# 512-column weight products, node halves from PSUM and an earlier gate transfer in a four-layer GNN kernel

### What is the reference?

```python
def _rgcn(x, W_rel, W_root, bias, src, dst, etype):
    xr = jnp.einsum('ni,rio->rno', x, W_rel)
    out = x @ W_root + bias
    for r in range(3):                     # mean of xr[r, src] over edges of relation r
        out = out + s / jnp.maximum(c, 1.0)[:, None]
    return out
def _gate(h, q, Wg, bg, Wq, bq):
    hg = jnp.einsum('bnf,gf->bng', h3, Wg[:, :F])
    qg = jnp.einsum('blf,gf->blg', q, Wg[:, F:]) + bg
    attn = jax.nn.sigmoid(hg[:, :, None, :] + qg[:, None, :, :])
    qi = jnp.einsum('bnlf,blf->bnf', attn, q)
    alpha = jax.nn.sigmoid(h3 @ Wq[:, :F].T + qi @ Wq[:, F:].T + bq)
    return alpha * jnp.tanh(qi) + (1.0 - alpha) * h3
...
h = relu(_rgcn(h, ...1)); h = _gate(h, ...); h = relu(_rgcn(h, ...2)); h = _gate(h, ...)
x = x + h                                  # L0
x = x + gat2(elu(gat1(norm_relu(x))))      # L1, then L2
x = x + gcn(norm_relu(x))                  # L3
```

### Which lines change?

A block of the query projection, the relation weights, the gate's node part and the first products of L1, L2 and L3 now holds 512 columns at half depth, and two such blocks make one 512-column result per row tile, in a whole PSUM bank (an odd last block keeps 256 columns). The gate's bias is added to the query projection by VectorE instead of being ScalarE's bias in the sigmoid. The root product comes before the messages of its tile. The halves of the node features are made one tile at a time, the high half by ScalarE and the low half by VectorE from a copy in PSUM. The gate's first rows are issued after weight block HG+4, and blocks HG+5 and HG+6 after them. L2's scores are multiplied and reduced in one VectorE instruction. The diff is cut to its core; G1A, G2A and GCN call `wide` in the same way, and PSUM banks are renumbered to suit.

```diff
+        def piece(e, rest, bank):
+            c0 = e // 2 * 512
+            if e == rest:
+                return slice(0, NT), slice(c0, c0 + 256), src_natural(bank)
+            return slice(e % 2, e % 2 + 1), slice(c0, c0 + 512), ps[:, bank, :].unsqueeze(1)
+        def g2a_bank(e):
+            return (4, 5, 2, 3)[e % 4]
+        def piece_wait(eng, i0, n0, e, rest):
+            if e % 2 == 0 and e != rest:
+                eng.wait_ge(S("nat_mm"), n0 + e // 2 + 1)
+            else:
+                eng.wait_ge(S("w_used"), i0 + e + 1)
...
+            sp.dma_start(inv[:, :, :].rearrange("p r n -> p (r n)"), ins["bgrow"].partition_broadcast(P)).then_inc(S("ld_bg"), 16)
...
-                weights(done, HG[g] + 3 + RAW)
+                weights(done, HG[g] + 5)
                 done = HG[g] + 3 + RAW
-                sp.wait_ge(S("qg_lo"), 3)
+                sp.wait_ge(S("w_used"), ROOT[g] + 3)
                 qg_rows(0, 0, S("lhs_q"))
-                for j in range(3):
-                    sp.wait_ge(S("hg_lo"), 3 * g + j + 1)
-                    hg_rows(0, 0, slice(j * 256, (j + 1) * 256), S(f"lhs_c{j}"))
+                for j, (n, cols) in enumerate(((1, slice(0, 512)), (3, slice(512, 768)))):
+                    sp.wait_ge(S("hg_lo"), 3 * g + n)
+                    hg_rows(0, 0, cols, S(f"lhs_c{j}"))
+                weights(HG[g] + 5, done)
...
+            def wide(i, part, bank, a, fresh=None, tiles=NT):
+                w_wait(i)
+                wb = wblock(i, KT // 2, 512)
+                terms = [(t, kt) for t in range(tiles) for kt in range(3 * part, 3 * part + 3)]
                 if fresh:
-                    pairs.sort(key=lambda p: (p[1] // 2, p))
-                for n, (t, kt) in enumerate(pairs):
-                    if fresh and n % 4 == 0:
-                        pe.wait_ge(S(fresh[0]), fresh[1] + n // 4 + 1)
-                    m = mm3(pe, ps[:, bank, t * 256:(t + 1) * 256],
-                            tuple(h[:, kt, t * P:(t + 1) * P] for h in a), tuple(q[:, kt, :] for q in wb),
-                            n == 0 or (kt == 0 and not fresh), kt == KT - 1, skip_group_check=bool(fresh))
+                    terms.sort(key=lambda p: (p[1] // 2, p))
+                seen = part
+                for t, kt in terms:
+                    if fresh and kt // 2 >= seen:
+                        seen = kt // 2 + 1
+                        pe.wait_ge(S(fresh[0]), fresh[1] + seen * (fresh[2] if len(fresh) > 2 else 1))
+                    m = mm3(pe, ps[:, bank + t, :], tuple(h[:, kt, t * P:(t + 1) * P] for h in a),
+                            tuple(q[:, kt % 3, :] for q in wb), kt == 0, kt == KT - 1)
+                    if kt == KT - 1 and t < tiles - 1:
+                        m.then_inc(S("nat_mm"), 1)
...
+                if j < 2:
+                    wide(QG + j, j, 0, (qTH, qTL), tiles=QT)
...
-                    if j >= 4:
-                        pe.wait_ge(S("rel_lo"), 9 * g + j - 3)
-                    natural(REL[g] + j, rel_bank(g, j), ht, ("hn_lo", 0) if g and j == 0 else None)
-                pe.wait_ge(S("rel_lo"), 9 * (g + 1))
+                        pe.wait_ge(S("qg_lo"), (4, 5)[j // 2])
+                    if j >= 4 and j % 2 == 0:
+                        pe.wait_ge(S("rel_lo"), 9 * g + j - (2 if j < 8 else 3))
+                    if j < 8:
+                        wide(REL[g] + j, j % 2, (j // 2 + 1 - g) % 2 * 2, ht, ("hn_lo", 0) if g and j < 2 else None)
+                    else:
+                        natural(REL[g] + j, 2 - 2 * g, ht)
+                pe.wait_ge(S("rel_lo"), 9 * (g + 1) - 1)
                 for j in range(3):
                     i = ROOT[g] + j
                     w_wait(i)
@@ -523,21 +560,24 @@
                     for o in range(2):
                         ot = 2 * j + o
                         if ot >= 4:
-                            pe.wait_ge(S("root_sum"), KT * g + ot - 3)
+                            pe.wait_ge(S("h2_lo"), KT * g + ot - 3)
                         dst = banks(root_bank(ot), 2)
+                        for kt in range(KT):
+                            mm3(pe, dst[:, R * N:(R + 1) * N], tuple(q[:, kt, o * P:(o + 1) * P] for q in wb),
+                                tuple(h[:, kt, :] for h in ht), kt == 0, kt == KT - 1)
+                        if ot == 0:
+                            pe.wait_ge(S("rel_lo"), 9 * (g + 1))
                         for r in range(R):
                             for st in range(NT):
                                 c0 = r * D + ot * P
                                 for k, xr in enumerate((xrH, xrL)):
-                                    pe.matmul(dst[:, r * N:(r + 1) * N], xr[:, st, c0:c0 + P], cr[:, st, r, :],
-                                              start=st == 0 and k == 0, stop=st == NT - 1 and k == 1)
-                        for kt in range(KT):
-                            m = mm3(pe, dst[:, R * N:(R + 1) * N], tuple(q[:, kt, o * P:(o + 1) * P] for q in wb),
-                                    tuple(h[:, kt, :] for h in ht), kt == 0, kt == KT - 1)
+                                    m = pe.matmul(dst[:, r * N:(r + 1) * N], xr[:, st, c0:c0 + P], cr[:, st, r, :],
+                                                  start=st == 0 and k == 0, stop=st == NT - 1 and k == 1)
                         m.then_inc(S("root_mm" if o == 0 else "w_used"), 1)
-                pe.wait_ge(S("h2_ready"), 3 * g + 2)
-                for j in range(3):
-                    natural(HG[g] + j, 4 + j, (h2H, h2L), None if j else ("h2_ready", 3 * g))
+                pe.wait_ge(S("h2_lo"), KT * g + 3)
+                for j in range(2):
+                    wide(HG[g] + j, j, 4, (h2H, h2L), ("h2_lo", KT * g, 2))
+                natural(HG[g] + 2, 6, (h2H, h2L))
...
+            act.wait_ge(S("w_used"), QG + 1)
+            split_hi(QG + 3)
+            for rt in range(QT):
+                if rt == QT - 1:
+                    act.wait_ge(S("w_used"), QG + 2)
+                    split_hi(QG + 4)
+                act.wait_ge(S("qg_sum"), rt + 1)
+                act.copy(qgH[:, rt, 0:512], ps[:, rt, :]).then_inc(S("qg_hi"), 1)
...
-                        act.activation(h32[:, ot, :], upd[:, o, :], ACT.Relu,
-                                       bias=bcol[:, KT * g + ot:KT * g + ot + 1]).then_inc(S("root_h"), 1)
+                        b1 = bcol[:, KT * g + ot:KT * g + ot + 1]
+                        act.activation(h2H[:, ot, :], upd[:, o, :], ACT.Relu, bias=b1)
+                        act.activation(ps[:, root_bank(ot), 0:N], upd[:, o, :], ACT.Relu, bias=b1)\
+                           .then_inc(S("root_relu"), 1)
+                        act.activation(h32[:, ot, :], upd[:, o, :], ACT.Relu, bias=b1).then_inc(S("root_h"), 1)
                     split_hi(ROOT[g] + j + 3)
                 table(ACT.Sigmoid)
                 for j in range(3):
-                    act.wait_ge(S("w_used"), HG[g] + j + 1)
-                    act.copy(hgH[:, :, j * 256:(j + 1) * 256],
-                             ps[:, 4 + j, :].rearrange("p (t w) -> p t w", t=NT)).then_inc(S("hg_hi"), 1)
-                    split_hi(HG[g] + j + 3)
+                    if j == 0:
+                        act.wait_ge(S("w_used"), HG[g] + 1)
+                        split_hi(HG[g] + 3)
+                    piece_wait(act, HG[g], NAT_HG[g], j, 2)
+                    t, cs, src = piece(j, 2, 4 + j)
+                    act.copy(hgH[:, t, cs], src).then_inc(S("hg_hi"), 1)
+                    if j:
+                        split_hi(HG[g] + j + 3)
...
-                        act.activation(z, z, ACT.Sigmoid, bias=bcol[:, 12 + ft:13 + ft]).then_inc(S("sig_ready"), 1)
+                        act.activation(z, z, ACT.Sigmoid).then_inc(S("sig_ready"), 1)
...
+            def gate_bias(rt):
+                if rt < QT - 1:
+                    dve.wait_ge(S("nat_mm"), NAT_QG + rt + 1)
+                else:
+                    dve.wait_ge(S("w_used"), QG + 2)
+                dve.tensor_tensor(ps[:, rt, :], ps[:, rt, :], bg[:, 0:512], ALU.add).then_inc(S("qg_sum"), 1)
...
-            def node_split(g, j):
-                dve.wait_ge(S("root_h"), KT * g + 2 * j + 2)
-                o = slice(2 * j, 2 * j + 2)
-                split((h2H[:, o, :], h2L[:, o, :]), h32[:, o, :]).then_inc(S("h2_ready"), 1)
+            def node_low(g, ot):
+                dve.wait_ge(S("root_relu"), KT * g + ot + 1)
+                dve.tensor_tensor(h2L[:, ot, :], ps[:, root_bank(ot), 0:N], f(h2H[:, ot, :]), ALU.subtract)\
+                   .then_inc(S("h2_lo"), 1)
...
+                    for v in range(2):
+                        m = dve.tensor_tensor_reduce(tmp[:, 2 * v:2 * v + 2, :].rearrange("p a b -> p (a b)"),
+                                                     src[:, 0, :], arow1[:, v, cs], 1.0, 0.0, ALU.mult, ALU.add,
+                                                     al[:, v, t.start, j // 2:j // 2 + 1])
...
+    def halves(w):
```

(181 more changed lines are left out.)

62 lines of the change are left out of this document (30 added, 32 removed).

### Where does the old version spend its time?

One profiled execution on the slowest core, in us unless ns is written; L12 is line 12 of the kernel. 1 busy time (PEld: TensorE's weight loads), 2 busy tenths in 40 slices (PEclk: granted clock), 3 DMA queues, 4 the chain that ended last, 5 costly groups with the idle time before them and its releaser, 6 DMA issues.

```text
span 788.6 us, 13680 instructions
## 1 busy us (share of the span) xinstructions
PE 718.7 (91%) x5029; PEld 631.4 (80%) x5035; DVE 529.1 (67%) x850; ACT 444.7 (56%) x577; POOL 478.3 (61%) x268
## 2 busy tenths in 40 slices
PE   7999999879999999999899999997969999897997
PEld 3569999757777789999767777796959799697966
DVE  6971165579999953118399999836495667787363
ACT  3952442479999944432489999744343235364321
POOL 0003774579999967883599999967312348338720
PEclk9999999999999999999999999999888999999999
DMA  8031453333123114552431311145310445203201
GB/s 337 0 121 44 158 175 125 113 74 75 42 52 98 51 46 163 196 197 81 121 81 41 75 46 41 72 170 214 147 40 1 156 161 175 78 2 113 88 20 41
DMA packets 19636, 79.45 MB, mean 101 GB/s; under 512 B 3584, under 2 KB 4480, under 8 KB 19328
## 3 DMA queue, kind: packets, MB, share of 16 engines
q1 hardware_dynamic: 19008, 75.06, 29.2%
q10 hardware_dynamic: 576, 3.67, 1.2%
HBM read 65.35 MB, written 0.79 MB: 84 GB/s over the span
## 4 chain that ended last, share of the span: by engine, by line
PE 62%; DVE 23%; ACT 5%; issue 5%; POOL 3%; DMA 1%; DVEq 0%; POOLq 0%; SPq 0%; ACTq 0%
PE ps L291 12%; PE ps L293 11%; PE ps L292 11%; PE ps L553 9%; PE ps L570 7%; DVE prod L1445 5%; ACT ps L973 2%; PE ps L455 2%; PE ps L392 2%; POOL fold L1205 2%; DVE ru L1753 2%; PE ps L580 2%; DVE h2H L1299 1%; PE ps L456 1%; PE ps L532 1%
## 5 line engine op out<-in xcount | busy, mean ns | idle before, releaser
L1189 POOL TENSOR_TENSOR wL<-wraw,wH 128x1536 fp32r<-128x1536 f32 x67 | 238.8, 3567 | 227.8 <-ACT wH L871 196.7
L1205 POOL TENSOR_TENSOR fold<-prod 128x512 f32<-128x512 f32 x176 | 219.2, 1282 | 21.6 <-PE ps L570 14.3
L1445 DVE TENSOR_TENSOR prod<-ps,qT 128x1024 f32<-128x1024 f32 x192 | 223.6, 1218 | 12.7 <-PE ps L570 7.0
L973 ACT ACTIVATE ps<-ps,bcol 128x1024 f32<-128x1024 f32 x192 | 206.2, 1091 | 20.1 <-PE ps L553 19.5
L553 PE MATMUL ps<-sel,lhs 128*128 128x512 f32 x384 | 139.7, 447 | 18.3 <-DVE prod L1445 12.8
L871 ACT CAST wH<-wraw 128x1536 fp32r<-128x1536 f32 x70 | 103.3, 1478 | 51.4 <-PE ps L293 51.4
L291 PE MATMUL ps<-wH,hTH 128*128 128x256 f32 x384 | 109.9, 286 | 3.8 <-DVE hTL L1295 3.0
L570 PE MATMUL ps<-eye,fold 128*128 128x128 f32 x704 | 108.3, 277 | 2.5 <-POOL fold L1205 2.2
L292 PE MATMUL ps<-wL,hTH 128*128 128x256 f32 x384 | 109.5, 285 | 0.0
L293 PE MATMUL ps<-wH,hTL 128*128 128x256 f32 x384 | 109.5, 285 | 0.0
L570 PEld LDWEIGHTS ps<-eye,fold 128*128 128x128 f32 x704 | 88.5, 147 | 21.0 <-POOL fold L1205 2.1
(11 more groups left out here) (241 smaller groups left out, 1468.0 us busy)
## 6 DMA issues: line engine op xcount, KB each, us to landing
wraw<-in_weights SPq DMA_DIRECT2D x70, 768.0 KB, 4.3
lhs<-qgH SPq DMA_DIRECT2D x32, 96.0 KB, 2.8
lhs<-qgL SPq DMA_DIRECT2D x32, 96.0 KB, 2.4
lhs<-hgH SPq DMA_DIRECT2D x14, 192.0 KB, 2.7
lhs<-hgL SPq DMA_DIRECT2D x14, 192.0 KB, 3.1
arow<-in_att ACTq DMA_DIRECT2D x1, 2048.0 KB, 8.9
qT<-in_qT SPq DMA_DIRECT2D x1, 1536.0 KB, 8.6
arow<-in_att SPq DMA_DIRECT2D x2, 768.0 KB, 7.1
```

Source lines behind the costliest of these rows:

```text
L973: act.activation(z, z, ACT.Sigmoid, bias=bcol[:, 12 + ft:13 + ft]).then_inc(S("sig_ready"), 1)
L1189: pool.tensor_tensor(wL[:, i % SPL, :], wraw[:, i % RAW, :], f(wH[:, i % SPL, :]), ALU.subtract)\
L1205: pool.tensor_tensor(fold[:, k % FR, :], src[:, 0:CH // 2], src[:, CH // 2:CH], ALU.add)\
L1445: dve.tensor_tensor(prod[:, k % PR, :].rearrange("p (l n) -> p l n", n=NB), banks(2 * (k % ZR), 2).rearrange("p (l n) -> p l n", n=NB), q. ...
```

### How fast was the old version?

| | |
|---|---|
| time, median of 3 runs | 788.48 us (784.87 to 790.5) |
| profiled execution | 790.42 us, span 788.6 us |
| TensorE matmul busy | 718.7 us (91%) |
| VectorE, GpSimd, ScalarE busy | 529.1, 478.3, 444.7 us |
| weight block: high half by ScalarE, low half by GpSimd, mean | 1478, 3567 ns |
| 128x512 out of PSUM: high half by ScalarE (L944), low half by VectorE (L1412), mean | 587, 688 ns |
| chain that ended last | PE 62%, DVE 23%, ACT 5%, issue 5%, POOL 3% |

### What did the forecast say?

TensorE was taken to bound most of what is touched. Savings of 6, 2.6 and 1 us less 2 for the clock, nearly 8 us off 788.5, gave 780.5 us, range 769 to 787.

### What happened to the run time?

About level: a run takes 0.48% less time than it did.

| | before | after |
|---|---|---|
| time, median | 788.47 us (784.87 to 790.5, 20 runs) | 784.58 us (781.0 to 788.28, 20 runs) |
| ratio | | 0.9952 (95% interval 0.9937 to 0.9967) |
| span of the profiled execution | 788.6 us | 782.9 us |

The change made the kernel faster by 0.5%, 3.9 us between the medians, where 8 were forecast. The two profiled executions, one run each, lie 5.7 us apart; that of the kernel before, at 790.42 us, was 2.0 us above its median.

What follows compares the result with a forecast made beforehand.

Steps and rivals of the forecast that it cites:

- 6 us for the wider products: QG, both REL, G1A, G2A and GCN: 512-column half-depth blocks take 4.1 us instead of 4.3, saving about 6 us.
- 2.6 for the order of the root terms: Both layers: root terms ahead of the messages hide the last eviction pair, 1.3 us each, 2.6 us together.
- 1 for a tail in the attention: G2A: dropping the separate reduction saves a tail of about 1 us.
- 2 for the clock at the gates: Both gates: TensorE idles at the opening, and a lower granted clock afterwards may cost 1 us at each.
- 'faster by over 1%': Whole kernel: the outcome faster by over 1%, given a chance of 0.52, against 0.41 for within 1%.
- the new order of transfers turns the gain of the node halves into a wait in both gates: Both gates: ScalarE casts block HG+5 before the first sigmoid, its load issued only after the last low half (386.8 us).
- the first sigmoid comes no later than it did: Layer two's gate: load landing 4.3 us after issue, then a 1.48 us cast; sigmoid at 392.6 us, formerly 392.44.
- the sum up to the third root tiles: Both layers, up to the third root tiles: rates for the wider blocks plus 2.6 us for root order give 6.6 us.
- the load landing at 9 us: Both gates, strongest way to a slower run: load queued behind the gate's rows lands at 9 us, not 4.3; 792 us.
- what the node halves give: Layer two's gate: node part ends at 385.5 us, where the first sigmoid formerly began at 392.44.

Runs made afterwards that it cites:

- the order put back: The change with only the order of the transfers put back: both loads HG+5 and HG+6 ahead of the gate's first rows, as in the kernel before; 776.85 us, ratio 0.9874.

### Why was the prediction wrong in its size, and right in its mechanism?

**The main cause of the measured outcome.** The change gained on nearly every stage up to the two gates and lost most of it at their opening, because it moved the load of weight block HG+5 (a block of the blend, multiplied over 120 us later) behind the gate's first rows while ScalarE still casts that block before the first sigmoid. ScalarE idled for 6.51 and 6.63 us there. With nothing but that cast moved behind the gate the kernel took 767.76 us instead of 784.58; with nothing but that load issued ahead of the rows again it took 770.1. By the end of L0 the profiled executions of these two were 13.1 and 10.4 us ahead of the change's; what the medians show beyond that is not taken apart, and L1, whose length goes with the granted clock, has a part in it. The order alone, put into the kernel before, made that one 13.9 us slower (802.04). By the medians, a change that could have been worth 18 to 20 us was worth 3.9.

**The forecast of 780.5 us (769 to 787), 8 us faster.** It was the sum of 6 us for the wider products, 2.6 for the order of the root terms and 1 for a tail in the attention, less 2 for the clock at the gates. The direction was right and the measured 784.58 lies in the range, but the gain was half of the forecast one, and 'faster by over 1%' had been given the larger chance, where it was 0.5%. Two terms failed: the 2 us for the gates, where 3.4 were lost because the openings themselves had been put at nothing, and the 6 us for the products, which were worth about 4.

**Right: that the new order of transfers turns the gain of the node halves into a wait in both gates.** The prediction named the block, the cast and the reason: its load is issued only after the last low half of the node part. The traces show that chain link by link: high half, low half, two issues of rows, load, cast, sigmoid, 8.1 us where the kernel before needed 1.4.

**Wrong in size: that the first sigmoid comes no later than it did, and that a lower clock costs 1 us a gate.** The sum let the load be issued with the last low half, land 4.3 us later, and be cast in 1.48, so that layer two's sigmoid would come at 392.6, as before, leaving the upstream gain whole but for 2 us of clock. Put on the same footing (388.71 plus the 6.03 us that layer two had gained by its third root tile, 362.21 to 356.18), it came at 394.7. Of the 2.1 us, 1.3 are two transfers of gate rows which SyncE issues ahead of the load, 0.58 and 0.60 us each with a pause, 0.3 the load (4.59 us instead of 4.3), and 0.5 the node part itself. Layer one's sigmoid likewise lost 1.5 us of its 3.3 (162.44 to 160.61). Together the openings cost 3.8 us against the third root tile, and not nothing. The clock did fall to 0.50 at the opening, yet from there on no cost of it shows in the sum: the gate's last sums of layer one start at 281.88 and 279.38 us, so that 1.83 us ahead had become 2.50, and in layer two 3.73 became 3.44 by the residual sum (542.61 and 539.17). The sigmoids, now without a bias, also took 1010 ns in the mean instead of 1091, so a cost of the clock may be hidden behind that; no run takes the two apart. Openings and clock together took 3.4 us (6.8 us were won by the third root tiles, 3.29 in layer one and 6.03 less 2.50 in layer two, and 3.44 were left) where 2 had been allowed.

**Wrong in size: 6 us for the 512-column products.** It rested on spacings of 0.229 us for 512 columns, taken from warm-up products that use one weight tile, and 0.120 for 256. In the kernel after, TensorE's timeline of the node part reads (start, modelled duration, line, tiles):

```profile
143.11 0.39 PE L309 MATMUL ps<-wL,h2H 128*128 128x512 f32 x1
143.34 0.39 PE L310 MATMUL ps<-wH,h2L 128*128 128x512 f32 x1
143.57 0.39 PE L308 MATMUL ps<-wH,h2H 128*128 128x512 f32 x1
...
148.76 0.28 PE L309 MATMUL ps<-wL,h2H 128*128 128x256 f32 x1
148.88 0.28 PE L310 MATMUL ps<-wH,h2L 128*128 128x256 f32 x1
149.00 0.28 PE L308 MATMUL ps<-wH,h2H 128*128 128x256 f32 x1
```

18 products of 512 columns took 4.19 us there (138.69 to 142.88), 0.233 each, against 0.237 to 0.240 for two of 256: about 0.1 us a block, 2 to 4 us over 32 blocks. With every wide product issued as two of 256 columns the kernel took 788.71 us, 4.1 more (the intervals allow 1 to 6.5). The Trainium skill, "TensorE: Matmul & The Clock Gate", section "Wait — 56ns, not 53.3ns?", gives 215.7 ns from start to start at 512 columns and the higher clock; no row of these products is that short, and the measured 0.233 us decides.

**Right, by the traces: 2.6 us for the root terms ahead of the messages.** The kernel before waited 1.40 us for VectorE's last low half ahead of its first message product in each layer (120.48 and 351.22 us); in the kernel after TensorE has no such pause. TensorE's timeline of the kernel before, with the idle time and what ended it in brackets:

```profile
120.48 0.39 PE L532 MATMUL ps<-cr,xrH 128*128 128x256 f32 x1 [1.40 <-DVE xrL L1412]
```

No run puts that order back alone.

**Right by luck: the sum up to the third root tiles.** The prediction's rates give 6.6 us there, 20 of the 32 blocks at 0.2 and the 2.6 of the root terms, and 6.8 were won. But in the run with products of 256 columns the third root tiles came only 1.3 us later in layer one and 0.7 more in layer two, so the width gave half of its share. A pause of 0.88 us that the kernel before makes at 313.06 us, in the second relation stage, is gone as well, which no term had counted; the rest is not taken apart.

**Too hopeful: a tail of 1 us from the attention layer whose scores are now reduced in the multiplication.** From the last statistics before that layer (628.36 and 624.87 us) to its first score copy (672.63 and 667.72) 1.4 us were saved, eight wide blocks included, of which the next 7 us gave 0.6 back. The remaining 0.8 is about what the width of eight blocks gives at 0.1 us each, which leaves next to nothing for the tail. No run takes that part out alone.

**Named and not met: the load landing at 9 us, for 792 us.** That was the strongest way to a slower run. Behind the gate's rows the load landed 4.46 and 4.59 us after its issue.

**Right: what the node halves give.** The prediction let the node part of layer two end at 385.5 us, where the last high half had started at 390.47. On the same footing it started at 386.05 (380.02 plus 6.03), 4.4 us earlier than before, and 4.1 in layer one. With the node halves alone put back the kernel took 793.17 us, 8.6 more. So the wait at the openings did not make them worthless: the late load follows the last high half, and without the halves it would have come later still.

### What carries over to other kernels?

When one queue issues two kinds of transfers, follow each to the instruction that needs it first: a load whose result is used 120 us later may still be awaited now, if an engine that works in program order converts it ahead of urgent work. The cheaper cure is often not to choose which kind goes first, but to move the conversion, or to let through just the one load that is awaited. A part of a change that cancels another is best found by putting each back alone: here 3.9 us net hid 8.6 us won by the node halves and 10 to 14 lost by the order of the transfers.

### What did the runs show of the hardware that was not expected?

- SyncE was held for about 0.6 us by each transfer of gate rows (0.58 to 0.67 us on its timeline around the first opening), so two issues ahead of a load cost it 1.3 us before it was even issued.
- The granted clock of the first attention stage, the same work in both kernels, was 0.84 in the profiled executions of before and after (541 to 563 and 538 to 560 us), but 1.00 in that of the kernel with 256-column products (540 to 561), and the stretch from there to the next layer's statistics took 58.7 us in the first two (566.74 to 625.43, 563.22 to 621.94) and 55.9 in the third (563.21 to 619.07). From the last statistics ahead of L1 to the last ahead of L2, the eight profiled executions fall into three groups: 82.1 to 82.4 us with three stretches of some 7 us at 0.50 (before, after, one load ahead), 79.7 to 80.0 with two (the cast behind the gate, the node halves put back, the order alone), 77.0 to 77.2 with one (the order put back, products of 256 columns). One such stretch costs about 2.6 us, and what decides their number is not shown. Two profiled executions can so be 5 us apart in a stage whose work is the same; a mark ahead of L1 is free of this, a span or a median is not.
